# A ViT–Mamba–MoE tower on one core: an early activation table, first decays ahead of the turned u's copy, the last expert groups in pairs, and new slots

**Trace summary.** One profiled execution on the slowest core, in us unless ns is written; L12 is line 12 of the kernel. 1 busy time (PEld: TensorE's weight loads), 2 busy tenths in 40 slices (PEclk: granted clock), 3 DMA queues, 4 the chain that ended last, 5 costly groups with the idle time before them and its releaser, 6 DMA issues.

```text
span 683.2 us, 13868 instructions
## 1 busy us (share of the span) xinstructions
PE 634.6 (93%) x4726; PEld 575.6 (84%) x4726; DVE 511.5 (75%) x834; ACT 484.3 (71%) x1270; POOL 492.0 (72%) x364
## 2 busy tenths in 40 slices
PE   8779998989799998899989998999989999999996
PEld 8669898878678997799978987899878888988885
DVE  2789887988788979877888979778976776734323
ACT  1479968689999798778889788679878777412110
POOL 0058785879979887688889886788898888723222
PEclk9999999999989999999999999999999999999999
DMA  7401102112124333463244443462254553425761
GB/s 237 154 24 47 50 26 92 48 46 71 47 82 137 117 107 123 128 190 98 97 142 148 140 125 99 144 193 94 87 160 133 179 174 108 126 71 160 228 203 43
DMA packets 36655, 79.83 MB, mean 117 GB/s; under 512 B 5149, under 2 KB 15882, under 8 KB 36586
## 3 DMA queue, kind: packets, MB, share of 16 engines
q1 hardware_dynamic: 35360, 78.58, 37.1%
q10 hardware_dynamic: 1226, 0.37, 0.2%
HBM read 77.95 MB, written 0.98 MB: 116 GB/s over the span
## 4 chain that ended last, share of the span: by engine, by line
PE 61%; ACT 18%; DVE 12%; issue 6%; POOL 2%; DVEq 0%; POOLq 0%; ACTq 0%
ACT da L932 11%; PE pM L702 10%; PE pGG L677 8%; PE pXX L619 8%; PE pYY L635 8%; PE pGG L685 5%; DVE hs L1235 5%; ACT dT L945 4%; PE pYY L637 3%; PE pXX L621 3%; PE pF L545 2%; PE pXX L436 2%; DVE pF L1161 2%; POOL hc L1386 2%; PE pXX L677 1%
## 5 line engine op out<-in xcount | busy, mean ns | idle before, releaser
L1386 POOL TENSOR_TENSOR hc<-hs,cb 128x768 f32<-128x768 f32 x192 | 349.2, 1832 | 55.2 <-DVE hs L1235 33.2
L1235 DVE TENSOR_TENSOR_SCAN hs<-da,pXX 128x384 f32<-128x384 f32 x342 | 315.5, 945 | 80.1 <-PE pXX L621 68.0
L932 ACT ACTIVATE da<-dt,aneg 128x191 f32<-128x191 f32 x768 | 279.1, 444 | 0.0
L635 PE MATMUL pYY<-idn,hc 128*128 128x128 f32 x768 | 155.2, 284 | 0.9 <-POOL hc L1386 0.8
L1398 POOL TENSOR_TENSOR hm<-hm,rwb 128x384 f32<-128x384 f32 x64 | 64.0, 1000 | 93.3 <-DVE hm L1247 88.7
L619 PE MATMUL pXX<-idn,dT 128*128 128x128 f32 x576 | 115.7, 283 | 11.6 <-DVE hs L1235 10.8
L635 PEld LDWEIGHTS pYY<-idn,hc 128*128 128x128 f32 x768 | 121.7, 201 | 2.7 <-POOL hc L1386 2.0
L945 ACT ACTIVATE dT<-uT,bt 128x384 f32<-128x384 f32 x192 | 106.7, 606 | 0.0
L637 PE MATMUL pYY<-idn,hc 128*128 128x128 f32 x384 | 105.5, 275 | 0.0
L619 PEld LDWEIGHTS pXX<-idn,dT 128*128 128x128 f32 x576 | 70.6, 142 | 37.3 <-issue 23.1
L702 PE MATMUL pM<-dn_w,hm 128*96 128x192 f32 x512 | 94.7, 329 | 1.6 <-POOL hm L1398 1.6
(11 more groups left out here) (195 smaller groups left out, 728.2 us busy)
## 6 DMA issues: line engine op xcount, KB each, us to landing
gu_w<-wgu SPq DMA_DIRECT2D x64, 384.0 KB, 3.3
cb<-c_dram SPq DMA_DIRECT2D x64, 384.0 KB, 3.7
dn_w<-wd SPq DMA_DIRECT2D x64, 192.0 KB, 2.4
rwb<-rw_dram SPq DMA_DIRECT2D x64, 192.0 KB, 3.7
xb<-x SPq DMA_DIRECT2D x4, 192.0 KB, 4.6
inw<-in_w SPq DMA_DIRECT2D x1, 576.0 KB, 6.0
out<-outb SPq DMA_DIRECT2D x4, 144.0 KB, 2.0
outw<-out_w SPq DMA_DIRECT2D x1, 288.0 KB, 8.8
```

Of the source, the lines that this page charges most:

```text
L635: pe.matmul(y_sum[c][:, 0:128], hc[:, v % HC, e, 0:TA, a], idn[:, 0:128], start=(first and a == 0), stop=(last and a == 1), is_transpose=T ...
L932: act.activation(da[:, v % DA, a * T + 1:(a + 1) * T], dt[:, b % 2, c, 1:T], ACT.Exp, scale=aneg[:, c, n:n + 1]).then_inc(s["da_ready"], 1)
L1235: dve.tensor_tensor_scan(hs[:, v % HS, at], da[:, v % DA, at], (pG + pX)[x_bank(2 * v + e)][:, 0:2 * T], 0.0, ALU.mult, ALU.add).then_inc( ...
L1386: pool.tensor_tensor(hc[:, v % HC].rearrange("p e t a -> p e a t"), hs[:, v % HS].rearrange("p (e a t) -> p e a t", e=2, a=2), cb[:, G % C ...
```

**Starting point.**

| what | value |
|---|---|
| time, median of 3 | 684.38 us |
| profiled execution: time / span | 685.04 us / 683.2 us |
| mean granted TensorE clock | 0.984 |
| PE busy | 634.6 us (93%) |
| PEld busy | 575.6 us (84%) |
| DVE busy | 511.5 us (75%) |
| ACT busy | 484.3 us (71%) |
| POOL busy | 492.0 us (72%) |
| chain that ended last | PE 61%, ACT 18%, DVE 12%, issue 6%, POOL 2% |
| HBM read | 77.95 MB, 116 GB/s over the span |

**Reference program.**

```python
h = tok(x)                                   # 4 images, 192 tokens of 192 features each
h = layernorm(h + (h + mamba(h)))            # the Mamba block adds its own input
h = layernorm(h + moe(h))

# mamba: 384 channels, 64 states
xn = layernorm(h) * ln_w + ln_b
xc, z = split(xn @ in_proj_w.T)
xs = silu(conv4(xc) + conv_b)
dtp, Bm, Cm = split(xs @ x_proj_w.T)
dt = softplus(dtp @ dt_proj_w.T + dt_proj_b)
for t: hst = exp(dt[t] * -exp(A_log)) * hst + dt[t] * Bm[t] * xs[t];  y[t] = hst @ Cm[t]
out = ((y + xs * D) * silu(z)) @ out_proj_w.T

# moe: 64 experts of width 64, softmax router, top 8 renormalised to rw
for e: acc += rw[:, e] * ((silu(x @ w_gate[e]) * (x @ w_up[e])) @ w_down[e])
```

**Modification.**

- ScalarE runs one Tanh on a tile of zeros right after issuing its loads.
- For image 0 a new semaphore, `dt_first`, tells that a chunk's dt is written; the first decays wait for it instead of `u_ready`. Two of the first step's four decays come ahead of the copy of the turned u, two behind it.
- In the last image's experts two quads' gate products go together: four `gate_main`, then two `gate_rest`, then the four `down` products of the pair before.
- Fills: 18 become 16 after the first embedding, 5 become 16 ahead of turning u, 6 become 1 behind it, 7 become 4 in the last tail.
- `LEAD` 3 to 2 and `GROW` 2 to 3: decays run two steps ahead of the scan rather than three, from step 2 on.
- Slots of the background pieces are new.

```diff
-LEAD = 3
-GROW = 2
+LEAD = 2
+GROW = 3
...
-EARLY = 0
-NORM_FILL = 7
-MOE_STEPS = (35, 40, 48, 53, 60, 65, 72, 76, 80, 84, 88, 93, 97, 107, 112, 120)
+NORM_FILL = 4
+MOE_STEPS = (35, 40, 48, 53, 60, 65, 72, 76, 80, 84, 89, 93, 98, 107, 112, 118)
...
-PE_EARLY = dict(embed0=7, ... in5=41, ... dt0=53,
+PE_EARLY = dict(embed0=4, ... in5=45, ... dt0=57,
...
-ACT_EARLY = dict(... dt0=54, dt12=58, copy0=71, copy12=76, uT01=78, uT2=81)
+ACT_EARLY = dict(... dt0=60, dt12=58, copy0=71, copy12=79, uT01=78, uT2=81)
...
-DVE_EARLY = dict(h=12, hn=13, conv01=28, conv2=38, z0=36, xs=41, z12=49, poly0=59, poly12=72)
+DVE_EARLY = dict(h=12, hn=12, conv01=28, conv2=38, z0=42, xs=37, z12=49, poly0=62, poly12=70)
...
-                    keep_clock(pX[1], 18)
+                    keep_clock(pX[1], 16)
...
-            def gate_up(mb, q):
-                gate_main(mb, q, 0)
-                gate_main(mb, q, 1)
-                gate_rest(mb, q)
+            def gate_up(mb, *qs):
+                for q in qs:
+                    gate_main(mb, q, 0)
+                    gate_main(mb, q, 1)
+                for q in qs:
+                    gate_rest(mb, q)
...
-            keep_clock(pX[1], 5)
+            keep_clock(pX[1], 16)
             turn_u(0, (0,))
-            keep_clock(pX[1], 6)
+            keep_clock(pX[1], 1)
             spread(0, 0)
...
-            for q in range(EARLY, ALONE):
-                gate_up(NB - 1, q)
-            for q in range(QUADS):
-                down(NB - 1, q, 0)
-                down(NB - 1, q, 1)
-                if q + ALONE < QUADS:
-                    gate_up(NB - 1, q + ALONE)
+            for q in range(0, QUADS + 2, 2):
+                if q < QUADS:
+                    gate_up(NB - 1, q, q + 1)
+                for d in range(max(q - 2, 0), q):
+                    down(NB - 1, d, 0)
+                    down(NB - 1, d, 1)
...
-            def decay(v):
+            def decay(v, states=range(G4)):
...
-                    act.wait_ge(s["u_ready"], c + 1)
+                    act.wait_ge(s["dt_first"], c + 1)
...
-                for a in range(G4):
+                for a in states:
...
             load_weights(act, False)
+            act.wait_ge(s["warm_set"], 1)
+            act.activation(lexp[:, 0, :], warm[0:TT, 0:64], ACT.Tanh)
...
+            decay(0, (0, 1))
             copy_uT(0, (0,))
-            decay(0)
+            decay(0, (2, 3))
...
-                    order.done(dve.tensor_tensor(dt[:, 0, c:c + 1, :], poly[c], vmax[:, c:c + 1, :], ALU.add))
+                    dve.tensor_tensor(dt[:, 0, c:c + 1, :], poly[c], vmax[:, c:c + 1, :], ALU.add).then_inc(s["dt_first"], 1)
...
-                first_u(f, 0)
+                first_u(0)
```

More of the change, by code:

```diff
@@ L54 @@
 PE_AT = dict(y01=3, y2=5, out_proj=15, h1T=20, router=22, wT=28, embed0=34, embed1=27, hnT=40, in0=43, in1=47, in2=51,
-             in3=37, in4=57, in5=58, x_proj=62, b_proj=63, dt0=65, dt12=69, uT01=83, uT2=82)
-PE_EARLY = dict(embed0=7, embed1=10, hnT=19, in0=26, in1=24, in2=30, in3=29, in4=39, in5=41, x_proj=47, b_proj=47, dt0=53,
+             in3=36, in4=57, in5=58, x_proj=62, b_proj=63, dt0=65, dt12=69, uT01=83, uT2=82)
+PE_EARLY = dict(embed0=4, embed1=10, hnT=19, in0=26, in1=24, in2=30, in3=29, in4=39, in5=45, x_proj=47, b_proj=47, dt0=57,
                 dt12=56, uT01=77, uT2=77)
 ACT_AT = dict(y01=1, y2=3, h1=21, h1T=19, lexp=25, rwT=30, out=45, hn=39, hnT=44, z0=54, conv=57, z12=58, x_proj=64,
[L59 to L62, removed]
-DVE_EARLY = dict(h=12, hn=13, conv01=28, conv2=38, z0=36, xs=41, z12=49, poly0=59, poly12=72)
[L64 to L67, removed]
+              dt0=70, dt12=62, copy0=76, copy12=84, uT01=81, uT2=84)
+ACT_EARLY = dict(hn=16, hnT=21, z0=38, conv=40, z12=49, x_proj=47, dt0=60, dt12=58, copy0=71, copy12=79, uT01=78, uT2=81)
+DVE_AT = dict(y01=5, y2=6, res=18, h1=7, logit=24, top=23, route=26, sum=36, out=32, h=36, hn=32, conv01=49, conv2=55,
+              z0=58, xs=63, z12=61, poly0=72, poly12=77)
+DVE_EARLY = dict(h=12, hn=12, conv01=28, conv2=38, z0=42, xs=37, z12=49, poly0=62, poly12=70)
+POOL_AT = dict(h1=17, hn=35, out=34)
+POOL_EARLY = dict(hn=16)
+SP_AT = dict(x=33, rw=35, out=39, c=71)
+SP_EARLY = dict(x=8, c=46)
 def log1p_coefficients():
@@ L267, in vit_mamba_moe @@
             h_ready front_rstd hn_ready hnT_done hnT_ready in_done z_tanh gate_ready conv_ready conv_tanh xs_ready xp_done
-            dtr_ready c_out bt_ready dtp_done vabs_ready vexp_ready vmax_ready u_ready dt_copied uT_done uT_copied dT_act
+            dtr_ready c_out bt_ready dtp_done vabs_ready vexp_ready vmax_ready u_ready dt_first dt_copied uT_done uT_copied dT_act
             dT_pool x_made da_ready scan_done hc_done y_added yT_copied y_back y_taken op_done tail_rstd h1_ready h1T_done
@@ L585, in tail @@
                 if b == NB - 1:
-                    for q in range(EARLY):
-                        gate_up(b, q)
                     for w in moe[NB - 2]:
@@ L1168, in first_dt, with first_u @@
                     dve.wait_ge(s["vmax_ready"], c + 1)
-                    order.done(dve.tensor_tensor(dt[:, 0, c:c + 1, :], poly[c], vmax[:, c:c + 1, :], ALU.add))
-                def first_u(order, c):
-                    order.wait()
+                    dve.tensor_tensor(dt[:, 0, c:c + 1, :], poly[c], vmax[:, c:c + 1, :], ALU.add).then_inc(s["dt_first"], 1)
+                def first_u(c):
+                    dve.wait_ge(s["dt_first"], c + 1)
                     for to, at_t in ((slice(0, T), slice(0, T)), (slice(T, T + TB), slice(TA, T))):
@@ L1191, in first_softplus @@
                 horner(f, poly[2], 0, slice(2, 3), 1)
-                first_u(f1, 1)
+                first_u(1)
                 for n in range(2, DEG + 1):
@@ L1199, in first_softplus @@
                 first_dt(f, 2)
-                first_u(f, 2)
+                first_u(2)
             def conv(b, c, k, src):
```

**Forecast.** No engine bounds all: first a PE, ACT and DVE chain, then DVE and ACT at the hand-over, then nearly full PE. Gains 3.4 + 0.75 + 1.4 + 0.8 = 6.4 us take 684.4 to 678.0 us, range 673.5 to 682.0.

**After the run.** New time over old: 0.9874, so faster.

The changed kernel takes 676.34 us, the median of four runs (672.8 to 678.63), against 684.68 us for four runs of the kernel before. The ratio is 0.9874, with a 95% interval of 0.9851 to 0.9896: 7 to 10 us faster. The profiled executions differ by 7.6 us (685.04 and 677.44 us).

A forecast was written before the change was run, and what follows sets the result against it.

The forecast's parts named there:

- the pairing of the last image's expert groups: Last image's experts: each change of row height costs 0.17 us and pairs halve 16 changes, a gain of 1.4 us.
- The opening: Start of image 0, one chain through PE, ACT and DVE: early table load, fewer fills, no DVE wait; about 3.4 us.
- The table load ahead of the turned hn: Opening, ACT: the 1.28 us load begins only when the turned hn has arrived; loaded beforehand, that time goes.
- Two fills fewer: Opening, PE ahead of the turn: worth about 0.4 us more, at 0.12 us for each half.
- DVE's wait of 1.82 us ahead of its first scan: Opening: one fill behind turning u and half the decays before the copy remove this wait, a gain of 1.8 us.
- The middle: Hand-over to image 1: polynomial two slots earlier, decays one step less ahead; 0.8 us gain, guessed between loss 3 and gain 5.
- The fill at the end: End of the kernel: seven fills take 1.76 us on the chain; three fewer give 0.75 us.
- The strongest way to the other side: Three hand-overs: scans starve with one decay less in store, 2.8 us loss each, giving 687.2 us; slower had chance 0.04.

**Why the prediction was right in its sum and wrong in its parts.**

The forecast was 678.0 us (673.5 to 682.0) and the measurement 676.34: the side and the range hold. Of the 6.4 us of the sum, one large term was almost twice too large and two were too small; that they came out within 1.7 us of the measurement is in part luck, as the errors have opposite signs.

**The main cause is the pairing of the last image's expert groups.** The kernel before with the pairs alone took 680.46 us against 684.39, 3.9 us of the 8.3; traces at the same clock put it at 4.1 us. The prediction gave 1.4 us: "each change of row height costs 0.17 us. Pairs halve 16 changes." The step that failed is the count. A quad goes from full rows to half rows and back, so 16 quads have 32 changes. The kernel before shows both in its weight loads, 0.23 us without a load on entering the half rows (8 products take 0.85 us instead of 0.65) and 0.22 on leaving them; the prediction read only the second. With the pairs kept but each quad's half-row products put back behind its own full-row ones, the end was 3.19 us longer: 8 pairs of 0.40 us. The other 0.9 us was no part of the prediction: in two traces at the full clock single quads reached the first down product 0.67 and 0.76 us before GpSimd's result, and four quads' products ahead of it fill that time; another 0.16 us of waiting went ahead of the last down product. The Trainium skill, in "TensorE: Matmul & The Clock Gate", section "The mechanism", says that a weight load overlaps with products in flight only where the row group differs. The trace agrees for the two halves, which alternate without a pause (0.63 us for 8 loads). It differs for full rows, whose loads follow one another without a pause too while products run (1.33 us for 8), so in this kernel the pause belongs to the change.

**The opening was forecast at 3.4 us and gave about 1.8** (those changes alone: 682.61 us against 684.39, 1.1 to 2.4 us). Three of its terms are to be told apart.
- The table load ahead of the turned hn, 1.28 us: worth nothing that was measured. The activation behind it waits for all loads of its group, and the last of them, convb, of 1.5 KB, landed at about 12.3 us before, when the table was ready at 12.40. Without the early Tanh the changed kernel took 675.66 us, no longer than with it (676.34). In three other executions of kernels with the late table and 18 fills convb landed 0.3 to 1.4 us before the table was ready, so that there an early table would have gained up to that much; with two fills fewer, as in the run without the Tanh, the table was ready 0.9 us ahead of the landing. The prediction read a releaser (PE) from the row of the table load and did not ask when the other awaited transfers landed. The Trainium skill, in "ScalarE: Activation LUTs", section "What ACT_TABLE_LOAD costs", has about 1283 ns for the load itself, beside a drain of about 1380 ns for a switch of tables. The trace agrees on the load with 1.28 us, and the activation starts right behind it (12.40 and 12.42 us), so the price was right and the place on the path was not.
- Two fills fewer, 0.4 us: the fills took 3.73 us instead of 4.18, and PE turned hn 0.70 us sooner (9.84 instead of 10.54 us), but the same landing took most of it back, and PE stood 1.98 us instead of 1.74. In this execution the clock then fell: the in-projections ran at 0.57 from 14 to 18 us, and the first u was written 0.64 us later than before.
- DVE's wait of 1.82 us ahead of its first scan: gone, as forecast. From the start of the first u to the first scan it takes 2.83 us instead of 4.73 (1.90 less, for 1.8 forecast):

```profile
28.96 0.48 DVE L1174 SCALAR_TENSOR_TENSOR u<-dt,xs 128x192 f32<-128x192 f32 x2
```

```profile
29.60 0.48 DVE L1175 SCALAR_TENSOR_TENSOR u<-dt,xs 128x192 f32<-128x192 f32 x2
```

So the first scan was 1.26 us sooner, and nothing of this was left at step 4. The embedding of image 1, moved to an earlier slot, put 1.21 us of PE between the two spreads of step 3, and that step took 3.61 us instead of 2.22. The clock alone doesn't explain it: with the opening's changes alone, the embedding at its old slot and the lower clock over nearly the same stretch (38.0 to 44.8 us, against 38.2 to 45.0), step 3 took 2.46 us. No run moved this slot by itself. Nor is the loss the rule: the changed kernel with only the half-row products put back, its clock full in the in-projections, was 2.58 us ahead at the first scan and still 1.98 us at step 10.

**The middle was forecast at 0.8 us, as a guess, and gave 2.** The mechanism named, the polynomial two slots earlier, is right. That number alone took the hand-over's step 42 from 146.62 to 143.86 us, 2.35 us of it between steps 35 and 42, and the kernel to 683.57 us (0.5 to 2.1 us faster; in its trace 1.2 us of the gain went again between steps 48 and 60). The copy of dt moved alone gave no gain (step 42 at 148.04 us, after a later start, in its one execution), although ACT's wait of 8.67 us for u was the largest at that place. PE's first turn waits for this copy, but the copy starts within 0.1 us of u's end whether ACT has stood 8.67 or 5.74 us ahead of it, so the late u held both. The term was too small because PE's two waits for the turn, 1.80 and 1.29 us, were not read, nor the clock behind them (0.57 from 142 to 146 us before, 1.00 after; it fell at the hand-over in all four profiled executions with the old slot of the polynomial, and in none of the four with the new one); the prediction had only PE's 7.86 busy us of 12.

**The fill at the end** was forecast at 0.75 us and gave 0.67 (1.76 to 1.09 us on the chain).

**The strongest way to the other side**, scans starving at three hand-overs because decays run one step less ahead, did not come, and no trace shows the 2.8 us that it put on each. The lead over the kernel before is 2.03 us at step 66 and 2.07 at the last, over two more hand-overs; at the first, a scan waited 0.60 us for decays. The waits only changed places: from 120 to 600 us DVE's scans waited 11.8 us for decays, in 17 places, against 3.5 us in 6 before, and 61.2 us for the spreads of the later groups against 68.0. The look-ahead was not undone by itself, so its own worth stays open, like that of the other slots.

The three parts tried alone make 3.9 + 1.8 + 1.2 = 6.9 us, and with the fill 7.6, against 8.3 measured (7 to 10 by the interval): the parts add up within what can be measured.

**What to carry to other kernels.**

Count what a reordering saves at both edges of a block, entering and leaving, and read each edge from its own rows. Before a load or a table is moved off the path, list everything that the instruction behind it waits for and when each of these arrived; the one that the profile names is only the last one that it saw. Where a background chain ends in front of a full engine, look for the engine that stands still at its end (here PE, for 1.80 us) rather than for the longest wait (here ACT's 8.67 us).

**What the runs showed of the hardware that was not expected.**

- Between products over 128 rows and over two blocks of 64 rows, in float32, the weight loads pause for 0.22 or 0.23 us, in both directions; 8 half-row products take 0.85 us behind a change and 0.65 us without one.
- A transfer of 1.5 KB, issued among large ones, took 8.6 to 9.7 us to land in eight profiled executions, and an idle PE behind it can cost more than the wait. These are the 4 us of the in-projections in the changed kernel and, with the same opening code, in the kernel whose half-row products were put back (busy us of the engines, clock, DMA):

```profile
14.00:18.00 4.00, 4.00 (x16) 4.00 (x15) 2.97 (x8) 0.00 (x0) 0.00 (x0) 0.57 0.11 37
```

```profile
14.00:18.00 4.00, 4.00 (x31) 4.00 (x30) 3.38 (x9) 0.40 (x2) 0.00 (x0) 1.00 0.18 59
```

PE had stood 1.98 us in the first and 1.57 us in the second. At the lower of the two levels (1.2 instead of 2.4 GHz) for most of that stretch, the second group of in-projections took 2.77 us instead of 1.46, and the first scans started at 32.43 and 31.11 us. So the worth of one and the same opening moves by more than a microsecond from execution to execution.
- A fall of the clock elsewhere weighs as much. In the kernel before the clock was 0.86 from 178 to 202 us, in image 1; the profiled execution of the opening's changes alone had 1.00 there, and went from 0.90 us behind the kernel before at step 48 to 1.43 us ahead at step 66. That is why a single trace says less of the opening than its ten runs.
